# Parameters and low-rank split ahead of the first attention, statistics behind it; second pair's first exponentials in SBUF and its attention from tile 9

### Which function is being tuned?

```python
def step(carry, kv_t):                      # _wkv, for each token
    aa, bb, pp = carry
    ww = u + kt
    q = jnp.maximum(pp, ww)
    e1, e2 = jnp.exp(pp - q), jnp.exp(ww - q)
    y_t = (e1 * aa + e2 * vt) / (e1 * bb + e2)
    ...

x = x + _wkv(time_decay, time_first, _layernorm(x), ctx_2048)
n = _layernorm(x)
w_up = ((w_up_q - 7.5) * repeat(w_up_scale, 64, axis=1)).T      # w_down the same
y1 = n @ w_up + b_up + n @ w_up_lora_a @ w_up_lora_b
x = x + relu(y1) @ w_down + b_down + relu(y1) @ w_down_lora_a @ w_down_lora_b
```

### What was edited?

SP issues its DMAs in another order: the two parameter vectors first, the low-rank rows and columns ahead of the first weights. DVE splits the low-rank rows and the first quarter of the columns before its first dequantisation; the statistics of SECOND's tokens move from ahead of FIRST's attention to behind it. DVE itself multiplies and subtracts the last channel group of FIRST (`attended`) in place of POOL, and normalises token tile 1 of FIRST in place of ACT. SECOND's attention is placed at other tiles. The attention of u = 2 begins earlier among FIRST's tiles: the exponentials of its first two channel groups are written over `mix` in SBUF and not into the PSUM banks `turn`, so that they need not wait for the banks. `mean` and `variance` of u = 2 stand two tiles earlier on PE.

```diff
@@ -379,31 +379,35 @@
+            sp.dma_start(par[:, 0, :], decay).then_inc(par_in, 16)
+            sp.dma_start(par[:, 1, :], first).then_inc(par_in, 16)
             for j in FIRST:
                 load_mix(0, j)
-            sp.dma_start(par[:, 0, :], decay).then_inc(par_in, 16)
-            sp.dma_start(par[:, 1, :], first).then_inc(par_in, 16)
+            sp.dma_start(rows_raw, lora_rows).then_inc(lora_in, 16)
+            load_cols(0)
+            load_v(0, FIRST, 0)
             load_weights(0)
-            sp.dma_start(rows_raw, lora_rows).then_inc(lora_in, 16)
-            load_v(0, FIRST, 0)
-            load_cols(0)
+            load_weights(1)
+            load_v(0, FIRST, 1)
+            for c in range(2):
+                load_half(0, FIRST, c)
+            load_weights(2)
             for j in SECOND:
                 load_mix(0, j)
-            load_weights(1)
-            load_v(0, FIRST, 1)
-            load_weights(2)
-            for c in range(KT):
+            for c in range(2, KT):
                 load_half(0, FIRST, c)
             load_weights(3)
-            for q in range(1, CUTS):
-                load_cols(q)
-            sp.dma_start(bias_up[:], b_up).then_inc(bias_up_in, 16)
-            sp.dma_start(bias_dn[:], b_dn).then_inc(bias_dn_in, 16)
+            load_cols(1)
             load_v(0, FIRST, 2)
...
             load_weights(5)
+            load_cols(2)
+            load_cols(3)
+            sp.dma_start(bias_up[:], b_up).then_inc(bias_up_in, 16)
+            sp.dma_start(bias_dn[:], b_dn).then_inc(bias_dn_in, 16)
+            for j in ALL:
+                load_tokens(1, j, tokens1[j])
             load_v(1, SECOND, 0)
...
@@ -577,12 +577,12 @@
             nc.gpsimd.tensor_tensor(expo[:, 0, :], base[:], par[:, 0, :], ALU.pow).then_inc(par_step, 1)
-            ln1(0, FIRST)
             nc.gpsimd.tensor_scalar(expo[:, 1, :], par[:, 1, :], 0.0, -1.0, ALU.max, ALU.mult).then_inc(par_step, 1)
             nc.gpsimd.tensor_scalar(expo[:, 2, :], par[:, 1, :], 0.0, None, ALU.min).then_inc(par_step, 1)
+            ln1(0, FIRST)
             pool.wait_ge(par_step, 3)
+            nc.gpsimd.tensor_tensor(alpha[:], base[:], expo[:, 1, :], ALU.pow).then_inc(par_done, 1)
             nc.gpsimd.tensor_scalar(expo[:, 0, :], expo[:, 0, :], -1.0, None, ALU.mult).then_inc(par_step, 1)
-            nc.gpsimd.tensor_tensor(alpha[:], base[:], expo[:, 1, :], ALU.pow).then_inc(par_done, 1)
             pool.wait_ge(par_step, 4)
@@ -592,14 +592,12 @@
             wkv(0, FIRST, 1)
-            ln1(1, SECOND)
             weight_scale(3)
...
             residual(0, FIRST, 2)
-            wkv(0, FIRST, 3)
-            residual(0, FIRST, 3)
             weight_scale(4)
+            ln1(1, SECOND)
             ln2(0, FIRST)
@@ -609,25 +607,25 @@
                     weight_scale(n)
-                if i in (1, 3, 5, 7):
-                    wkv(1, SECOND, i // 2)
+                if i in (1, 4, 5, 7):
+                    wkv(1, SECOND, (1, 4, 5, 7).index(i))
                 hidden_lo(0, FIRST, i)
-                if i in (1, 3, 5, 7):
-                    residual(1, SECOND, i // 2)
-                if n < 2 * HT:
-                    weight_scale(n + 1)
-                if i == 4:
+                if i in (1, 4, 5, 7):
+                    residual(1, SECOND, (1, 4, 5, 7).index(i))
+                if i == 2:
                     ln1(2, ALL, True)
...
                     ln2(1, SECOND)
-                if i == 14:
-                    wkv(2, ALL, 0)
+                if n < 2 * HT:
+                    weight_scale(n + 1)
+                if i in (11, 13):
+                    wkv(2, ALL, i // 2 - 5)
...
                 hidden_lo(1, SECOND, i)
-                if i in (0, 3, 6):
-                    wkv(2, ALL, i // 3 + 1)
-                if i == 8:
+                if i in (1, 4):
+                    wkv(2, ALL, i // 3 + 2)
+                if i == 6:
                     ln1(3, ALL)
@@ -694,17 +692,19 @@
                     act.wait_ge(zp_done, 2 * (w - 1) + c - 1)
-                if c >= 2:
+                if first and c >= 2:
+                    act.wait_ge(nlo_done, 2 * KT)
+                elif c >= 2:
                     act.wait_ge(den_done, KT * u + c - 1)
-                elif first:
-                    act.wait_ge(nlo_done, 2 * KT)
-                elif c == 0:
+                elif not first and c == 0:
                     act.wait_ge(dev_done, KT * w)
-                elif c == 1:
+                elif not first:
                     act.wait_ge(newton_done, 2 * w)
-                nc.scalar.activation(turn[c % 2][:], mix[:, c, :], ACT.Exp).then_inc(e_done, 1)
-            def exp_scaled(u, js, c):
+                place = mix[:, c, :] if first and c < 2 else turn[c % 2][:]
+                nc.scalar.activation(place, mix[:, c, :], ACT.Exp).then_inc(e_done, 1)
+            def exp_scaled(u, js, c, staying=False):
                 cols = columns(js)
...
@@ -817,16 +818,16 @@
             weight_centre(4)
+            weight_hi(3)
+            cols_split(1)
             act.wait_ge(ln1_done, 2)
...
             exp_k(3)
-            weight_hi(3)
-            weight_centre(5)
             exp_scaled(1, SECOND, 0)
-            cols_split(1)
-            norm(0, FIRST, acc)
+            norm(0, FIRST, FIRST[:1], acc)
             for k in range(KT):
                 norm_hi(0, FIRST, k, n_bank[k])
+            weight_centre(5)
             kv_scaled(1, SECOND, 0)
@@ -836,15 +837,16 @@
                 hidden(0, FIRST, i)
-                if i == 3:
-                    kv_scaled(1, SECOND, 2)
-                    seed(1, SECOND, 2)
                 if i == 6:
...
                     seed(1, SECOND, 3)
-                if i == 11:
+                if i == 8:
                     exp_c(2, 0, True)
-                    exp_scaled(2, ALL, 0)
+                    exp_scaled(2, ALL, 0, True)
+                if i == 10:
+                    kv_scaled(2, ALL, 0)
+                    seed(2, ALL, 0)
+                    exp_c(2, 1, True)
                 if n < 2 * HT:
@@ -855,49 +857,48 @@
                     cols_split(i // 4 + 2)
-                if i == 1:
+                if i == 2:
                     kv_scaled(1, SECOND, 1)
...
                 if i == 3:
+                    kv_scaled(1, SECOND, 2)
                     exp_scaled(1, SECOND, 3)
+                    seed(1, SECOND, 2)
                 if i == 8:
-                    norm(1, SECOND, turn)
+                    norm(1, SECOND, SECOND, turn)
                 if i in (9, 10):
...
                         norm_hi(1, SECOND, k, turn[k % 2])
+                if i == 10:
+                    exp_scaled(2, ALL, 1, True)
+                if i == 11:
+                    kv_scaled(2, ALL, 1)
+                    exp_c(2, 2, True)
+                    seed(2, ALL, 1)
+                    exp_scaled(2, ALL, 2)
                 if i == 12:
-                    exp_c(2, 1, True)
-                    kv_scaled(2, ALL, 0)
-                    seed(2, ALL, 0)
-                    exp_scaled(2, ALL, 1)
-                if i == 13:
-                    exp_c(2, 2, True)
+                    exp_c(2, 3, True)
+                if i == 14:
+                    kv_scaled(2, ALL, 2)
+                    exp_scaled(2, ALL, 3)
                 if i == 15:
-                    kv_scaled(2, ALL, 1)
-                    seed(2, ALL, 1)
+                    seed(2, ALL, 2)
...
                 hidden(1, SECOND, i)
-                if i == 0:
-                    exp_c(2, 3, True)
-                    exp_scaled(2, ALL, 2)
                 if i == 1:
-                    kv_scaled(2, ALL, 2)
+                    kv_scaled(2, ALL, 3)
                 if i == 2:
-                    seed(2, ALL, 2)
-                    exp_scaled(2, ALL, 3)
-                if i == 4:
-                    kv_scaled(2, ALL, 3)
                     seed(2, ALL, 3)
+                if i == 6:
+                    sum_high(2)
                 if i == 8:
-                    sum_high(2)
-                if i == 10:
                     for c in range(KT):
                         square(2, c)
+                if i == 9:
+                    square_high(2)
                 if i == 11:
-                    square_high(2)
-                if i == 13:
                     root_seed(2)
...
@@ -1088,6 +1090,25 @@
                     nc.vector.bn_aggr(mv2[:, j, :], st2[:, j, :]).then_inc(mv2_done, 1)
+            def norm(u, j, bank):
+                dve.wait_ge(ln2_done, u + 1)
+                nc.vector.tensor_scalar(xin[:, j, :], bank[j % 2][:], rstd2[:, j:j + 1], shift2[:, j:j + 1],
+                                        ALU.mult, ALU.add).then_inc(n_done, 1)
+            def attended(u, js, c):
+                done = KT * u + c
+                y = mix[:, js[0]:js[-1] + 1, c * P:(c + 1) * P]
+                dve.wait_ge(num_done, done + 1)
```

(110 more changed lines are left out.)

### What did one profiled run look like?

How to read it: one execution, slowest core, us unless ns; L and a number is a source line. 1 busy time by engine, 2 the same in 40 slices (tenths; PEclk the granted TensorE clock), 3 DMA queues, 4 the chain that set the end, 5 groups by cost and what they waited for, 6 DMA issues and landing times.

```text
span 809.5 us, 10866 instructions
## 1 busy us (share of the span) xinstructions
PE 764.6 (94%) x3708; PEld 634.3 (78%) x3708; DVE 546.9 (68%) x734; ACT 334.8 (41%) x588; POOL 328.5 (41%) x297
## 2 busy tenths in 40 slices
PE   1488889899999999999999999999999999999998
PEld 1487888898888888888888888888888888888886
DVE  6778589869974799459874798559965798530001
ACT  4577664544333442434333433443343433432121
POOL 4659644427332454217432453216422544211221
PEclk9999999999999999999999999999999999999999
DMA  7264432034100530042100430052101400010001
GB/s 227 80 201 141 121 87 71 27 97 139 53 0 6 177 104 0 0 146 87 52 0 25 156 104 0 0 174 74 37 0 45 150 13 0 0 53 0 1 2 52
DMA packets 34606, 54.68 MB, mean 68 GB/s; under 512 B 8112, under 2 KB 10160, under 8 KB 34576
## 3 DMA queue, kind: packets, MB, share of 16 engines
q1 hardware_dynamic: 34576, 54.32, 21.3%
HBM read 45.89 MB, written 8.42 MB: 67 GB/s over the span
## 4 chain that ended last, share of the span: by engine, by line
PE 83%; DVE 7%; ACT 3%; POOL 3%; issue 3%; DMA 0%; SPq 0%; DVEq 0%; POOLq 0%; ACTq 0%
PE y L1420 14%; PE y L1419 13%; PE acc L1437 13%; PE y L1417 13%; PE acc L1436 13%; PE acc L1435 13%; DVE past L1018 2%; POOL wq_dn L572 1%; PE acc L1359 1%; DVE den L1040 1%; DVE den L1063 1%; DMA x_odd<-in_lora_rows 0%; POOL x_even L546 0%; DVE den L1061 0%; DVE kv L1031 0%
## 5 line engine op out<-in xcount | busy, mean ns | idle before, releaser
L563 POOL TENSOR_TENSOR h_lo<-relu,h_hi 128x512 fp32r<-128x512 f32 (+1 forms) x137 | 177.9, 1299 | 368.5 <-ACT relu L790 350.1
L784 ACT ACTIVATE h_hi<-y,bias_up 128x512 fp32r<-128x512 f32 (+1 forms) x144 | 92.3, 641 | 321.1 <-PE y L1420 320.5
L1417 PE MATMUL y<-n_hi,up_hi 128*128 128x512 f32 (+1 forms) x576 | 213.2, 370 | 3.2 <-ACT relu L790 3.1
L1420 PE MATMUL y<-n_hi,up_lo 128*128 128x512 f32 (+1 forms) x576 | 215.1, 373 | 0.0
L1419 PE MATMUL y<-n_lo,up_hi 128*128 128x512 f32 (+1 forms) x576 | 213.4, 370 | 0.0
L1437 PE MATMUL acc<-h_lo,dn_hi 128*128 128x512 f32 (+1 forms) x576 | 213.2, 370 | 0.0
L1436 PE MATMUL acc<-h_hi,dn_lo 128*128 128x512 f32 (+1 forms) x576 | 212.7, 369 | 0.0
L1435 PE MATMUL acc<-h_hi,dn_hi 128*128 128x512 f32 (+1 forms) x576 | 212.1, 368 | 0.0
L1417 PEld LDWEIGHTS y<-n_hi,up_hi 128*128 128x128 f32 x576 | 108.8, 189 | 24.3 <-ACT relu L790 4.1
L1419 PEld LDWEIGHTS y<-n_lo,up_hi 128*128 128x128 f32 x576 | 108.8, 189 | 21.8
L1436 PEld LDWEIGHTS acc<-h_hi,dn_lo 128*128 128x128 f32 x576 | 108.3, 188 | 21.0
(11 more groups left out here) (140 smaller groups left out, 733.3 us busy)
## 6 DMA issues: line engine op xcount, KB each, us to landing
vin<-in_ctx_t SPq DMA_DIRECT2D x28, 256.0 KB, 5.0
mix<-in_x_t SPq DMA_DIRECT2D x24, 256.0 KB, 3.2
wq_up<-in_q_up SPq DMA_DIRECT2D x16, 256.0 KB, 2.9
wq_dn<-in_q_dn SPq DMA_DIRECT2D x16, 256.0 KB, 3.2
x_odd<-in_x_t SPq DMA_DIRECT2D x16, 256.0 KB, 3.4
out<-x_even SPq DMA_DIRECT2D x16, 256.0 KB, 5.5
out<-x_odd SPq DMA_DIRECT2D x16, 256.0 KB, 5.5
bc<-scratch SPq DMA_DIRECT2D x6, 512.0 KB, 4.2
```

The source lines that it names most:

```text
L563: nc.gpsimd.tensor_tensor(h_lo[s][:, part], relu[:, relu_columns(js, i)], h_hi[s][:, part].bitcast(F32), ALU.subtract).then_inc(hlo_done, 1)
L784: nc.scalar.activation(h_hi[s][:, part], y1[i % 2][:, cols], ACT.Relu, bias=bias_up[:, i:i + 1]).then_inc(hhi_done, 1)
L1417: nc.tensor.matmul(y1[i % 2][:, cols], up_hi[:, k, cut], n_hi[:, k, cols], start=(k == 0), stop=False)
L1420: last = nc.tensor.matmul(y1[i % 2][:, cols], up_lo[:, k, cut], n_hi[:, k, cols], start=False, stop=(k == KT - 1))
```

### How long did it take before?

| | before |
|---|---|
| time, median of 3 (lowest to highest) | 811.37 us (811.17 to 811.85) |
| profiled execution: its own time, span | 811.27 us, 809.5 us |
| PE busy | 764.6 us, 94% of the span |
| PE busy in 0 to 20, 20 to 40, 40 to 60 us | 3.43, 9.52, 17.80 us |
| PE busy in 60 to 120, 120 to 160 us | 51.35 of 60, 36.41 of 40 us |
| PE busy in 160 to 700 us | 540 of 540 us |
| DVE busy, whole span; 120 to 160 us | 546.9 us (68%); 37.27 of 40 us |
| ACT, POOL busy | 334.8 us (41%), 328.5 us (41%) |
| TensorE's granted clock | 1.0 of full speed throughout |

### What was predicted before the run?

PE never idles from 160 us on, so only letting it reach its passes earlier could shorten the kernel. The sum 811.4 - 1.0 (front) - 0.3 (mean) was given as about 810.0 us, range 807.0 to 812.8 us.

### Did it help?

New time over old: 1.0145, so slower.

| | before | after |
|---|---|---|
| time, median (lowest to highest) | 811.52 us (811.17 to 811.85) | 823.14 us (822.73 to 824.16) |
| ratio, with its 95% interval | | 1.0145 (1.0128 to 1.0163) |
| profiled execution: its own time, span | 811.27, 809.5 us | 822.95, 821.2 us |
| PE, DVE, ACT, POOL busy | 764.6, 546.9, 334.8, 328.5 us | 770.2, 550.7, 335.8, 329.8 us |

The changed kernel is 11.6 us slower. The forecast was 810.0 us in a range of 807.0 to 812.8.

The account below looks back on a forecast made before the run.

Parts of the forecast that it names:

- DVE should meet a mean two tiles earlier: Third attention's mean, in FIRST's pass: starting some three tiles earlier removes PE's 0.3 us wait for DVE.
- Other waits in FIRST's pass I expect to shift and roughly cancel: PE's remaining waits in FIRST's pass: expected to move but roughly cancel, with no term in the sum.
- The strongest way to a slower kernel: Tiles 9 to 13: attention work holds back DVE's low parts, about 813.0 us; slower by over 0.2% had chance 0.24.
- two or three times more: Tiles 9 to 13: PE waits like the 1.2 us for `up_lo` would recur this often, ending at about 813.0 us.
- 2.3 us earlier residuals: First 160 us: moved statistics, column split and shorter last operations make FIRST's attention residuals roughly 2.3 us earlier.
- 1.0 us of it kept: First pass: of 2.3 us earlier residuals an estimated 1.0 us reaches it, as statistics, POOL's and ACT's work come between.
- the gain of the moved statistics: Ahead of FIRST's attention: SECOND's statistics, 1.29 us, leave DVE; parameters before the first tokens give about half back.
- the 0.8 us that the two shorter operations on DVE were to save: End of FIRST's attention: two POOL operations of 0.73 us become two on DVE of some 0.42 us, saving about 0.8 us.

### Why was the prediction wrong?

**The main cause.** The change puts two channel groups of the third pass's attention on DVE and ACT into tiles 9 to 13 of FIRST's pass, the stretch in which the same engines still make the weights' high and low parts. These parts go round in a chain (ACT centres, POOL scales, PE transposes, ACT writes the high part, DVE the low one, PE goes on), so whatever stands in the order of an engine ahead of its share is added to the round. With that attention, its mean and its variance put back to their old tiles the kernel took 812.22 us in place of 823.14. With the first group left early and the second moved behind the last weight part, where it was before the change (the third and fourth group and the mean moved back with it), it took 815.79 us. So of the 11.6 us (811.52 to 823.14 us) the early place of the second group makes about 7.4, the rest of the earlier attention, the first group in it, about 3, and the remainder of the change about 1. No run moved the first group alone.

The way it costs is seen in tile 13, where PE waits 6.4 us. DVE finishes the second group's denominator at 119.42 us. ACT has waited 2.03 us for it, then does that group's logarithm and exponentials and the result of tile 12 ahead of the centring of a weight part, at 122.47 us; POOL scales this part until 124.81 us, and only then can PE go on. From 119.4 to 122.6 us ACT is busy for 3.06 us and no other engine works.

**"DVE should meet a mean two tiles earlier."** This was right: the 0.3 us that PE waited for the sum behind the mean are gone, and the second pass of the first pair runs without a wait. But it was worth 0.3 us, and the price for it was left out of the sum.

**"Other waits in FIRST's pass I expect to shift and roughly cancel."** This is the step that failed: a term put at nothing without a row behind it. PE's recorded waits from 60 us to the end of SECOND's pass went from 12 us to 18 us, two of them 4.5 and 6.4 us long in tiles 10 and 13, and tile 12 follows tile 10 after 23.5 us in place of 12.0. (The sum itself, 811.4 - 1.0 - 0.3, gives 810.1 us and not 810.0, which changes nothing.) DVE is even less busy in the stretch after the change (27.1 of 36 us from 94 to 130 us, before 30.3), and still its attention work comes onto the time: with the four early pairs of scans shortened by 3.6 us in all, the kernel's median fell by 3.8 us, though the very execution in which the scans were measured was only 1.9 us shorter than the profiled one of the changed kernel. An engine in a chain need not be full to set its pace.

The rows of the stretch say it in one view, the busy time from 94 to 130 us (busy us of PE, PEld, DVE, ACT, POOL, granted clock, DMA share, GB/s), before:

```profile
94.00:130.00 36.00, 32.00 (x257) 30.68 (x258) 30.32 (x45) 21.80 (x47) 18.78 (x17) 1.00 0.32 93
```

after:

```profile
94.00:130.00 36.00, 23.79 (x153) 22.87 (x154) 27.11 (x38) 21.07 (x43) 18.03 (x15) 0.82 0.27 81
```

with the third pass's attention, its mean and its variance put back:

```profile
94.00:130.00 36.00, 31.82 (x255) 30.26 (x253) 29.40 (x44) 23.49 (x51) 18.23 (x17) 1.00 0.33 98
```

No engine is full in the middle row: PE has lost a quarter of its work, and the others have lost some as well. That is the sign of a chain, not of a load. It holds for the steps themselves; behind them, from 122.6 to 142.1 us, DVE is busy for 18.91 of 19.5 us, and there its load counts as well.

**"The strongest way to a slower kernel": attention work among tiles 9 to 13 "holds back those parts".** The mechanism named here, work in DVE's order that delays the low parts, is one half of the one that came, and it was given 813.0 us. ACT's wait for the denominators ahead of its weight work, the other half, was not in it. Its size was read from a wait of 1.2 us, to come "two or three times more". The row to size it by was the work itself: one denominator and its sums, at 0.68, 1.26, 0.75 and 1.27 us where nothing disturbs them, are 4 us a group, and the refinement and the numerator, at 0.68, 0.69 and 0.75 us, make it 6 us. Beside POOL they took more (4.9 us for the first group's denominator alone, 8.9 us for the second group in all).

**The front: 2.3 us earlier residuals, 1.0 us of it kept.** The residuals came 0.3 us earlier (32.44 after 32.71 us) and the first pass began 0.84 us later (its first matmul at 40.88 after 40.04 us). The parameter transfers ahead of the first tokens, for which half of the gain of the moved statistics had been taken off, cost about that: the first statistics start 0.8 us later. Two terms were missing. The column split now stands ahead of ACT's first exponentials and waits for its transfer until 8.04 us, so that these start at 8.58 in place of 7.22 us; PE's transposes and ACT's scaled exponential follow, which ends at 11.45 us, and so the attention starts 0.3 us later than before (11.55 after 11.21 us) and not some 0.8 us earlier. And DVE's last numerator took 1.27 us in place of 0.48: POOL, freed from the last residual, now scales a weight part at that moment (1.04 us from 30.21 us). That took back the 0.8 us that the two shorter operations on DVE were to save. Behind the residuals, the chain of SECOND's statistics, POOL's first norm and ACT's exponentials ends at 37.13 us, and only then can PE and ACT go on to the second norm. With the third pass's attention where it was, the whole rest of the change measured 0.17% slower (0.07 to 0.26%), about 1 us.

**ACT's waits.** A first reading blamed ACT, which stood 2.25 us waiting for a denominator ahead of a high part that PE needed, and 2.03 us for the next. With these operations moved behind the weight work the kernel took 821.9 us, 1.2 us less, and PE still waited 4.2 and 4.0 us, now for DVE: DVE's order alone holds PE nearly as long. Both hang on the same denominators. A kernel with both orders changed wasn't tried.

**The clock.** After each of the two long waits PE's granted clock stands at half its full rate (0.50 from 104 to 109.5 us and from 125 to 130 us); it also reads 0.50 from 70 to 72 us, ahead of the loss. It looks like a cause and is in the main a consequence: with matmuls of no use filling the waits the clock stayed at 1.0 in both stretches, though it fell to 0.56 to 0.58 from 96 to 100 us instead, and the kernel took 822.09 us, which can't be told from 823.14. The Trainium skill, TensorE: Matmul & The Clock Gate, "HAM oscillation — how this bites in real kernels", describes how a kernel that waits for long between bursts of matmuls starts each burst throttled. The trace agrees that the clock falls behind these waits. What it costs depends on who sets the pace behind it: with the waits filled PE was 2.8 us ahead at the start of SECOND's pass, and 0.7 us two tiles later, where ACT waited 5.04 us for DVE. In the kernel before, the granted clock reads 1.0 throughout. Yet at 41 us a matmul of 256 columns starts every 0.21 us there, and at 45 us every 0.12 us, a difference that this reading does not show.

**POOL beside DVE.** A pair of 255-column scans takes 1.25 us undisturbed and 2.61 us where POOL scales a weight part beside it. With POOL's scaling of the last eight parts cut to one column in 64, the pairs of the second group fell from 2.34 and 2.05 to 1.26 and 1.25 us, and the kernel from 823.14 to 818.94 us, in which POOL's own shorter work has a share. The Trainium skill, SBUF — State Buffer, "Who interferes with whom", says that a DVE instruction with two SBUF inputs contends with a GpSimd instruction that reads SBUF, and that this contention is an exclusive lock. The shortened scans agree: a pair of 31 columns took 0.33 us alone, and from 97.33 to 99.08 us where POOL ran one operation until 98.31 and the next until 99.00 us. Putting more DVE work among POOL's weight scaling made that work itself more expensive than where nothing disturbs it.

### What carries over to other kernels?

Before moving work earlier on an engine that looks idle, ask what chain that engine's instructions stand in there: in a stretch where several engines hand one product round, an operation put into the order of one of them can be paid nearly in full, whatever the engine's busy share (here 8.9 us of work on DVE, with what hangs on it, cost 7.4 us). Look also at who waits for its result: an engine that stands waiting in its order holds back all that comes behind. Size such a move by the duration of the moved work itself and not by the waits of the kernel before, and take durations from a place with the same neighbours, above all where DVE and POOL both read SBUF. A balance of 0.3 us at one wait says that relieving it is worth 0.3 us, until something else has made room.

### What did the runs show of the hardware?

What POOL's work adds to a pair of DVE's scans hardly depends on the scans' length. The same three places measured 2.61, 2.34 and 2.05 us with 255 columns, where an undisturbed pair takes 1.25 us, and 1.75, 1.42 and 1.16 us with 31 columns, where an undisturbed pair takes 0.33 us: 1.4, 1.1 and 0.8 us more, whichever the length. A copy of 128 by 2 elements takes 0.14 us undisturbed; behind the first of these pairs it took 0.94 us and ended, at 100.59 us, with POOL's scaling (100.57 us).
